# Two-layer conditioned linear attention on 8 cores: biases of q and of the output moved from TensorE products to seeded PSUM and the residual, film steps to GpSimd, one q copy to VectorE

**Profiler page.** One profiled execution on the slowest core, in us unless ns is written; L12 is line 12 of the kernel. 1 busy time (PEld: TensorE's weight loads), 2 busy tenths in 40 slices (PEclk: granted clock), 3 DMA queues, 4 the chain that ended last, 5 costly groups with the idle time before them and its releaser, 6 DMA issues.

```text
span 141.4 us, 2378 instructions; the slowest of 8 cores (138.5 to 141.4 us)
## 1 busy us (share of the span) xinstructions
PE 132.3 (94%) x882; PEld 108.2 (77%) x882; DVE 98.4 (70%) x206; ACT 75.3 (53%) x152; POOL 67.8 (48%) x86
## 2 busy tenths in 40 slices
PE   7957999999999999979999999999999999799992
PEld 7955677866888779856687888768778899686791
DVE  0319894765969996999879855369239967999431
ACT  4144479944549183566665679507370132855920
POOL 7436659949509999511556314910068001014530
PEclk9995999999999999999999999989999999999999
DMA  3899999999876948298920000044000000000322
GB/s 82 120 245 322 264 342 326 324 284 277 240 227 163 261 173 252 51 287 205 308 89 0 0 0 0 0 140 161 1 5 2 0 0 0 0 0 5 123 88 85
DMA packets 10539, 19.27 MB, mean 136 GB/s; under 512 B 1048, under 2 KB 1432, under 8 KB 10528
## 3 DMA queue, kind: packets, MB, share of 16 engines
q1 hardware_dynamic: 10528, 19.13, 46.3%
HBM read 18.08 MB, written 1.05 MB: 135 GB/s over the span
## 4 chain that ended last, share of the span: by engine, by line
PE 68%; DMA 11%; ACT 9%; DVE 5%; POOL 3%; issue 1%; SPq 1%; DVEq 0%; ACTq 0%
PE psum_w L383 37%; PE psum_k L383 12%; PE psum_t L390 6%; DMA x_rows<-in_x 6%; DMA raw_weights<-in_L_cond_film_out_W 5%; PE psum_k L510 4%; PE psum_t L522 3%; PE psum_k L497 2%; ACT turned L1007 2%; POOL w_low_k L1118 2%; PE psum_w L368 2%; PE psum_k L450 1%; ACT qT L1000 1%; ACT turned L967 1%; ACT turned_high L1013 1%
## 5 line engine op out<-in xcount | busy, mean ns | idle before, releaser
L967 ACT ACTIVATE turned<-psum_t,params 128x128 f32<-128x128 f32 x32 | 12.1, 457 | 9.5 <-PE psum_t L390 7.5
L1103 POOL TENSOR_TENSOR y_rstd<-y_var,minus_half 128x1 f32<-128x1 f32 x8 | 4.5, 562 | 25.4 <-DVE y_var L840 25.4
L1007 ACT ACTIVATE turned<-psum_t,film_shift,film_scale 128x128 f32<-128x128 f32 x32 | 12.1, 459 | 7.7 <-PE psum_t L390 7.7
L1118 POOL TENSOR_TENSOR w_low_o<-raw_weights,w_high_o 128x512 fp32r<-128x512 f32 x8 | 10.4, 1323 | 11.4 <-ACT w_high_o L955 11.4
L776 DVE SCALAR_TENSOR_TENSOR film_shift_rows<-raw_weights,emb_cols,film_shift_rows 128x512 f32<-128x512 f32 x14 | 13.9, 992 | 0.5
L1118 POOL TENSOR_TENSOR w_low_q<-raw_weights,w_high_q 128x512 fp32r<-128x512 f32 x8 | 10.6, 1358 | 7.1 <-ACT w_high_q L955 5.0
L980 ACT ACTIVATE v<-psum_w,v_mask 128x512 f32<-128x512 f32 x8 | 5.5, 689 | 15.7 <-PE psum_w L383 15.7
L383 PE MATMUL psum_k<-w_high_k,turned_high 128*128 128x512 f32 x32 | 10.9, 440 | 2.5 <-DVE turned_high L630 2.4
L1118 POOL TENSOR_TENSOR w_low_k<-raw_weights,w_high_k 128x512 fp32r<-128x512 f32 x7 | 9.4, 1364 | 6.1 <-ACT w_high_k L955 5.5
L1098 POOL TENSOR_TENSOR x_rstd<-x_var,minus_half 128x1 f32<-128x1 f32 x8 | 5.7, 710 | 11.9 <-DVE x_var L620 10.4
L996 ACT ACTIVATE q<-q 128x512 f32<-128x512 f32 x8 | 5.0, 631 | 11.8 <-DVE q L731 11.8
(11 more groups left out here) (135 smaller groups left out, 330.9 us busy)
## 6 DMA issues: line engine op xcount, KB each, us to landing
raw_weights<-in_L_cond_film_emb_W SPq DMA_DIRECT2D x4, 1024.0 KB, 15.6
raw_weights<-in_L_cond_W_emb SPq DMA_DIRECT2D x4, 1024.0 KB, 8.6
raw_weights<-in_L_cond_Wv SPq DMA_DIRECT2D x2, 1024.0 KB, 8.3
raw_weights<-in_L_cond_Wq SPq DMA_DIRECT2D x2, 1024.0 KB, 11.4
x_rows<-in_x SPq DMA_DIRECT2D x4, 256.0 KB, 7.9
raw_weights<-in_L_cond_Wk SPq DMA_DIRECT2D x4, 256.0 KB, 8.4
raw_weights<-in_L_cond_Wk SPq DMA_DIRECT2D x1, 1024.0 KB, 8.2
raw_weights<-in_L_cond_film_out_W SPq DMA_DIRECT2D x1, 1024.0 KB, 7.8
```

The lines of the kernel that those rows point to most:

```text
L967: act.activation(turned[:, t, c, :], first_xT(c) if first else psum_t[:, t % 2, c, :], ACT.Identity, scale=params[:, layer, LN_SCALE + c:L ...
L1007: act.activation(turned[:, t, c, :], psum_t[:, t % 2, c, :], ACT.Silu, scale=film_scale[:, layer, c:c + 1], bias=film_shift[:, layer, c:c ...
L1118: pool.tensor_tensor(w_low[m][:, c, :], slot[:, c, :], w_high[m][:, c, :], ALU.subtract)\
```

**Starting point.**

| | value |
|---|---|
| time, median of 2 | 145.07 us (144.5 to 145.65) |
| profiled execution | 143.17 us, span of its slowest core 141.4 us |
| spans of the cores | 138.5 to 141.4 us |
| TensorE products busy | 132.3 us, 94% of the span |
| TensorE weight loads busy | 108.2 us, 77% |
| VectorE busy | 98.4 us, 70% |
| ScalarE busy | 75.3 us, 53% |
| GpSimd busy | 67.8 us, 48% |
| share of TensorE in the chain that ended last | 68% |

**Reference program.**

```python
xn = layernorm(x, norm_scale, norm_bias)            # x: 8 x 512 x 512
q = softmax((xn @ Wq + bq) by head, axis=-1)        # over the columns of a head
k = softmax(masked(xn @ Wk + bk) by head, axis=rows)
v = masked(xn @ Wv + bv) by head
att = einsum('bhse,bhsd->bhed', k, v)
y = einsum('bhtd,bhed->bhte', q, att)
scale, shift = split(silu(emb) @ film_emb_W + film_emb_b)
h = layernorm(y, film_norm_scale, film_norm_bias) * (1 + scale) + shift
x = x + (silu(h) @ film_out_W + film_out_b)
```

**Change tried.** The q biases are no longer multiplied in: ScalarE writes a bias tile, spread over all 128 rows, into the PSUM bank, and the twelve products add to it. The output bias is added by VectorE to the residual rows. For layer 0 the spread tiles are made by two products of a one-row matrix of ones with a bias row, and copied to SBUF by ScalarE; for layer 1 a spread tile is loaded. VectorE takes the attention matrix straight from PSUM. The film scale and shift are made by GpSimd in six steps. The q copy of tile 3 goes from ScalarE to VectorE, TensorE's order in the q stage changes, and the two transpose banks are swapped. One warm-up group is dropped, and the last chunk of the first K weights is loaded ahead of x tile 2.

```diff
-WARM_UP = (15, 6, 4)
-EARLY, MIDDLE = 2, CHUNKS
-BIASED = [(Q, 0), (Q, 1), (O, 0), (O, 1)]
-BIAS_LOW_ROW = P // 2
+WARM_UP = (15, 6)
+EARLY, MIDDLE, LATE = 2, CHUNKS, 2 * CHUNKS
+BIASED = [(Q, 0), (O, 0), (Q, 1), (O, 1)]
...
-        bias_selector = sb("bias_selector", [P, len(BIASED), P], F32R)
+        bias_rows = k_exp[0:1, 0:2, :]
+        bias_spread = sb("bias_spread", [P, len(BIASED), DIM])
...
         film_scale_psum = psum_t[:, 0, :, :]
-        film_shift_psum = w_bank(O, 0).rearrange("p (c n) -> p c n", c=CHUNKS)
+        film_shift_psum = psum_t[:, 0, :, :]
+        def turn_bank(t):
+            return (t + 1) % 2
...
+            load_first_k(3)
             load_x(2)
-            load_first_k(3)
             load_x(3)
...
-                    load_biases()
+                    sp.dma_start(bias_v[:, :], a["bias_v"]).then_inc(bias_v_loaded, 16)
+                if RAW_ORDER[n] == ("weights", 1, Q):
+                    sp.dma_start(bias_spread[:, 2:4, :].rearrange("p n d -> p (n d)"), a["bias_spread_1"])\
+                      .then_inc(bias_loaded, 16)
...
-                bias_first = m in (Q, O)
                 passes = [(turned_high, w_high), (turned_high, w_low), (turned_low, w_high)]
                 if (layer, t) == (0, 0) and m in (K, V):
                     passes[1:] = passes[:0:-1]
...
                     for c in range(CHUNKS):
                         if between and n * CHUNKS + c in between:
                             between[n * CHUNKS + c]()
-                        if bias_first and n == 0 and c == 0:
-                            pe.matmul(bank[:, columns], bias_selector[:, BIASED.index((m, layer)), :],
-                                      alternating(bias_split[:, :])[:, columns.start // 2:columns.stop // 2, :],
-                                      start=True, stop=False)
-                            if m == O and t:
-                                pe.wait_ge(g_high_ready, (TILES - 1) * layer + t)
                         if n == 0 and first_high:
                             pe.wait_ge(first_high[0], first_high[1] + c + 1)
                         if t == 0 and lhs is turned_high:
...
                                 pe.wait_ge(w_low_ready[m], low_count(m, layer, c))
                         pairs = alternating(rhs[m][:, c, :])[:, columns.start // 2:columns.stop // 2, :]
                         mm = pe.matmul(bank[:, columns], lhs[:, t, c, :], pairs,
-                                       start=(not bias_first and c == 0 and n == 0),
-                                       stop=(c == CHUNKS - 1 and n == 2))
+                                       start=(m != Q and c == 0 and n == 0),
+                                       stop=(c == CHUNKS - 1 and n == 2), skip_group_check=(m == Q))
...
-                elif t == 0:
+                elif t == 1:
                     pe.wait_ge(film_added, 2 * layer + 1)
-                turn(t % 2, q, t, qT_psum)
+                if t == TILES - 1:
+                    pe.wait_ge(film_added, 2 * layer + 2)
+                turn(turn_bank(t), q, t, qT_psum)
...
-                if t == 0:
-                    pe.wait_ge(bias_selector_ready, 1)
-                    pe.wait_ge(bias_split_step, 2)
-                w_bank_free(layer, Q, t)
+                pe.wait_ge(q_seeded, nth(layer, t))
                 product(w_bank(Q, t), Q, layer, t, None, between=between).then_inc(q_psum, 1)
             def project_out(layer, t, between=None):
                 w_bank_free(layer, O, t)
-                if t == 0:
-                    pe.wait_ge(film_added, 2 * (layer + 1))
+                if t:
+                    pe.wait_ge(g_high_ready, (TILES - 1) * layer + t)
...
-                w_bank_free(layer, O, 0)
+                pe.wait_ge(qT_ready, nth(layer, 1))
                 pe.wait_ge(film_weighted, EMB_CHUNKS * (layer + 1))
                 for c in range(CHUNKS):
                     mm = pe.transpose(film_shift_psum[:, c, :], film_shift_rows[:, c * P:(c + 1) * P], ident[:, :])
                 mm.then_inc(film_summed, 1)
+            def spread_bias(n):
+                pe.wait_ge(bias_rows_loaded, 16)
+                pe.matmul(psum_w[:, n, :], ones[:, :], bias_rows[:, n, :], start=True, stop=True)\
+                  .then_inc(bias_spread_psum, 1)
...
-                    warm_up(WARM_UP[2])
-                    project_k(0, 0, {EARLY: lambda: turn_x(0, 1)})
+                    spread_bias(0)
+                    project_k(0, 0, {EARLY: lambda: turn_x(0, 1), CHUNKS - 1: lambda: spread_bias(1)})
...
+                    pe.wait_ge(bias_copied, 2)
...
+                project_q(layer, 1)
                 turn_film(layer)
-                project_q(layer, 1)
                 turn_q(layer, 0)
                 project_q(layer, 2)
                 attend(layer, 0)
                 turn_q(layer, 1)
-                project_q(layer, 3)
+                project_q(layer, 3, {LATE: lambda: (turn_film_shift(layer), turn_q(layer, 2))})
                 attend(layer, 1)
-                turn_q(layer, 2)
-                turn_film_shift(layer)
                 attend(layer, 2)
+                turn_y(layer, 0)
                 turn_q(layer, 3)
-                turn_y(layer, 0)
                 attend(layer, 3)
...
-                dve.tensor_copy(att_sums[:, :, :], att_sum[:, :, width:width + SUMS]).then_inc(att_step, 1)
+                dve.tensor_tensor(weighted, bias_v_of(layer),
+                                  att_sum[:, :, width + 1].unsqueeze(2).to_broadcast([P, CHUNKS, width]), ALU.mult)\
+                   .then_inc(att_step, 1)
+                dve.reciprocal(att_scale[:, :], att_sum[:, :, width]).then_inc(att_step, 1)
                 dve.wait_ge(att_step, steps + 1)
-                dve.tensor_tensor(weighted, bias_v_of(layer),
-                                  att_sums[:, :, 1].unsqueeze(2).to_broadcast([P, CHUNKS, width]), ALU.mult)\
+                dve.tensor_tensor(att_sum[:, :, 0:width], weighted, att_sum[:, :, 0:width], ALU.add)\
                    .then_inc(att_step, 1)
-                dve.reciprocal(att_scale[:, :], att_sums[:, :, 0]).then_inc(att_step, 1)
-                dve.wait_ge(att_step, steps + 2)
-                dve.tensor_tensor(weighted, weighted, att_sum[:, :, 0:width], ALU.add).then_inc(att_step, 1)
-                dve.wait_ge(att_step, steps + 4)
+                dve.wait_ge(att_step, steps + 3)
                 dve.wait_ge(att_zeros_ready, ATT_ZERO_PIECES)
                 att = att_of[layer]
                 if layer:
                     for h in range(P // width):
                         at = slice(h * width, (h + 1) * width)
-                        mm = dve.tensor_tensor(att[at, :, at], weighted[at], scale[at], ALU.mult)
+                        mm = dve.tensor_tensor(att[at, :, at], att_sum[at, :, 0:width], scale[at], ALU.mult)
...
-                    dve.tensor_tensor(att_first[:, :, :], weighted, scale, ALU.mult).then_inc(att_built, 1)
+                    dve.tensor_tensor(att_first[:, :, :], att_sum[:, :, 0:width], scale, ALU.mult)\
+                       .then_inc(att_built, 1)
...
-            def make_film(layer):
+            def add_film_shift(layer):
                 dve.wait_ge(film_summed, layer + 1)
                 dve.tensor_reduce(film_sums[:, 1, :], film_shift_psum, AX_X, ALU.add).then_inc(film_added, 1)
-                steps = FILM_STEPS * layer
-                scale, shift_ = film_scale[:, layer, :], film_shift[:, layer, :]
-                def param(r):
-                    return params[:, layer, r:r + CHUNKS]
-                dve.wait_ge(params_loaded, 16)
-                dve.wait_ge(film_added, 2 * layer + 2)
-                dve.tensor_tensor(scale, film_sums[:, 0, :], param(FILM_EMB_BIAS), ALU.add).then_inc(film_step, 1)
-                dve.wait_ge(film_step, steps + 1)
-                dve.scalar_tensor_tensor(out=shift_, in0=scale, scalar=1.0, in1=param(FILM_BIAS),
-                                         op0=ALU.add, op1=ALU.mult).then_inc(film_step, 1)
-                dve.wait_ge(film_step, steps + 2)
-                dve.scalar_tensor_tensor(out=scale, in0=scale, scalar=1.0, in1=param(FILM_SCALE),
-                                         op0=ALU.add, op1=ALU.mult).then_inc(film_step, 1)
-                dve.tensor_tensor(shift_, shift_, film_sums[:, 1, :], ALU.add).then_inc(film_step, 1)
-                dve.wait_ge(film_step, steps + 4)
-                dve.tensor_tensor(shift_, shift_, param(FILM_EMB_BIAS + CHUNKS), ALU.add).then_inc(film_step, 1)
             def divide_y(layer, t):
...
                 dve.tensor_tensor(turned_low[:, 0, :, :], turned[:, 0, :, :], turned_high[:, 0, :, :], ALU.subtract)\
                    .then_inc(g_low_ready[0], 1)
+            def bias_residual(layer, t):
+                if t == 0:
+                    if layer:
+                        dve.wait_ge(bias_loaded, 16)
+                    else:
```

(155 more changed lines are left out.)

3 lines of the change are left out of this document (removed).

**Outcome.** Run time went up by 1.2%.

| | before | after |
|---|---|---|
| median | 144.2 us (22 runs, 142.28 to 145.65) | 145.41 us (23 runs, 144.13 to 152.9) |
| ratio to before | | 1.0116, 95% interval 1.0081 to 1.0152 |
| profiled execution, span | 143.17 us, 141.4 us | 146.59 us, 144.8 us |
| TensorE products busy | 132.3 us, 94% | 132.3 us, 91% |
| VectorE / ScalarE / GpSimd busy | 98.4 / 75.3 / 67.8 us | 97.7 / 79.4 / 68.0 us |

What follows compares the result with a forecast made beforehand. TensorE, busy in 94% of the span, was taken to bound the kernel. Savings of 0.5 us in layer 0 and 1.6 us in layer 1 summed to 2.1 us less: 143.0 us, range 140.6 to 145.3.

Steps and rivals of the forecast that it cites:

- the two one-row products: Start of the kernel: the first stands in for warm-up products, the second falls beside a 0.60 us wait; counted as nothing.
- the predicted bubble: Layer 0, TensorE at q tile 2, seeded behind the exponential: about 2 us, eating what the q stage saves there.
- four residual additions: VectorE, each layer: about 0.69 us each; in layer 0 the attention sums come about 1.6 us later, in layer 1 nothing is delayed.
- the stage's gain: Q stage, layer 0: saving from removed bias products, eaten by the bubble, leaving about 0.5 us from out tiles 2 and 3.
- the last attend: Layer 1, attend 3: begins about 1.1 us earlier, by moving the q copy and taking film steps from VectorE.
- the bias products of out tiles 2 and 3: Out stage: their removal from TensorE saves about 0.5 us in each layer.
- seeds and additions holding up every q tile: Strongest way to slower: 0.69 us for each of eight q tiles, 5.5 against 2.6 us saved, 148.0 us; slower by over 2%: 0.06.

**Why the prediction was wrong.**

**The main cause of the measured outcome is TensorE's clock in the start.** The prediction counted nothing for the two one-row products that spread the biases over 128 rows: the first was to stand in for warm-up products, the second to fall beside a wait. As to their own length that was right. On the one core of the profiled execution whose clock did not fall, the start took 4.6 us from the transposes of x tile 1 to those of x tile 2, as before. On the seven others it took 6.0 to 8.2 us: the granted clock fell to 0.5 (1.2 GHz), on six of them around the second product and on the seventh ahead of it, and stayed there for 3.4 to 10.2 us, just where the K products follow each other without a wait and each takes twice as long. Before, it fell in the start on two cores, for 3.4 us. With only these products put into the kernel before, in place of its four warm-up products, it became 1.65% slower (0.85 to 2.46%), with a fall on six cores. With the same products made over 128 rows in the changed kernel, equally long, the fall went away on all but one core, and the time came to 143.09 us, 0.42% under before (0.86% under to 0.02% over) instead of 1.16% over it. This is the step that failed: the sum weighed a one-row product by its duration and its place, put its cost at nothing, and took the clock as given.

What of the exchange counts is settled only in part. Making the products 128 rows high was enough, without any warm-up. Putting the four warm-up products back and leaving the products at one row also kept the clock on seven of eight cores, in one trace. So, as far as one trace shows it, a one-row product does not bring the clock down by itself; it does not hold the clock as the full products did. The waits say the same. In the four kernels with full products at this place (the one before, the changed one with the warm-up products for the one-row ones, and two with 128-row products) the clock fell in the start on 5 of 32 cores, each time with 1.9 us or more of waits just ahead. In the three with one-row products and no warm-up products ahead it fell on 18 of 24, and on three of these TensorE had not waited at all since its first product.

The Trainium skill ("TensorE: Matmul & The Clock Gate", section "What's actually happening") says that a gate sets TensorE's clock by how busy the engine has been recently. Near 60 us this case's traces agree: behind a wait of about 2.2 us the clock fell on three of four cores of the changed kernel, and on 17 of 28 in all kernels with that wait; with the wait at 0.3 us it fell on 1 of 16. In the start the busy time that the profile shows does not tell it: on core 4, 12.00 us of 12 were busy, with the clock at 0.54 and 0.61 in the last eight, against 10.55 of 12 before at the full clock.

**Layer 0's q stage: the predicted bubble did not come, another did.** The forecast was that four residual additions would delay the attention matrix by 1.6 us and make a bubble of about 2 us at the second q transposes, which would eat the stage's gain and leave 0.5 us. The additions took 2.49 us, all before the attention sums ended, and VectorE still waited about 0.3 us for the sums. The forecast had read VectorE's wait ahead of the sums, 1.17 us, on the slowest core; on six of the eight cores before it was 1.90 to 2.33 us. The attention matrix, taken straight from PSUM, was ready 2.2 us after VectorE began on it, against 4.1 before, and TensorE showed no wait in the stage up to the y transposes. The variance of y tile 0 came about 1.0 us earlier, counted from the attention sums (13.5 us against 14.5 in the median of cores 4 to 7 before, 14.1 to 14.9). That gain ended in GpSimd's queue. There the low parts of the weights begin 0.6 us later, behind the seeds that ScalarE writes first, and the film scale takes 1.2 us among the low parts of O. So the factor of y tile 0 began 17.7 us after the sums, against 16.1 before, and up to 4.1 us after its variance. With this factor moved to the front of GpSimd's order the y transposes came at 17.0 us in place of 18.9, layer 0's second half took 31.5 us against 32.7 before, and the kernel measured 143.71 us, 1.0% less than the changed one. The wait had a second price: on three cores of the profiled execution it let the clock fall near 60 us, for up to 2.0 us more.

**Layer 1: the sign was right, the size was too large.** Expected were 1.6 us, 1.1 at the last attend and 0.5 from the bias products of out tiles 2 and 3. Measured were 0.7 us from the attention sums to the end, 37.3 against 38.0. All of it is at the last attend, which began 19.6 us after the sums against 20.3; it still waited 0.8 us, now for VectorE's copy. The copy had itself waited for TensorE, whose transposes of q tile 3 now stand behind those of y tile 0:

```profile
126.45 0.69 DVE L844 COPY qT<-psum_t 128x512 f32<-128x512 f32 x1 [0.34 <-PE psum_t L382]
```

The bias products of the out tiles gave next to nothing. Out tile 2 and the first half of out tile 3 took 4.32 us before, with 0.33 us of bias products in them (0.22 and 0.11), and they take 4.32 us without; only the last one, 0.11 us in the second half of out tile 3, shows as a gain. The low part of the gated y tile 3 comes from GpSimd, and the products now wait 0.2 us for it:

```profile
PE psum_w L375 <- POOL turned_low L1124: 0.2, 1, 0.2
```

**The sum, put right.** The forecast took 2.1 us off a time before of 145.07 us, the median of two executions; over 22 it is 144.2 us, and the changed kernel takes 145.41. It also called nearly the whole chain of waits from 20 us on TensorE's products; they are 96 of its 119 us, with 9.4 us of ScalarE, 7.8 of a load and 5.0 of VectorE between them. Over the timed runs, cores whose mean granted clock was 1.0 had spans of 139.5 us before and 138.7 after, 0.6% less; of the changed kernel's cores only 7 of 128 ran so, of before's 74 of 184. The mean granted clock of all cores was 0.970 after and 0.995 before. The change does shorten the work, by less than the 1.5% of the forecast. What makes it slower are the falls, and the metric takes the slowest of eight cores. With both places mended, full-row products in the start and the factor first, it measured 140.65 us, 1.5% under before (0.9 to 2.2%), with spans of 137.3 us at the full clock.

The kernel did become slower, but not by the way that the prediction named, seeds and additions holding up every q tile: in neither layer is a seed or an addition among TensorE's waits.

**What to carry to other kernels.**

Where the start of a kernel keeps TensorE's clock up with idle products, do not weigh what replaces them by its time alone: one-row products as long as 128-row ones did not hold the clock here; look at the granted clock of every core, since one core with a fall sets the time of eight. Before small steps are moved to an engine because it is idle on average, look at what stands behind them in its queue: here film steps of 1.2 us and low parts of weights stood between a variance and the factor that TensorE waited for. A product taken off TensorE is worth its duration only as long as the operand of the next one is already there.

**What the runs showed of the hardware that was not expected.**

- A one-row fp32 product of 512 columns (two instructions) took 1.12 us, a 128-row one 1.02: the rows left out saved no time. With them the clock fell to 0.5 on seven of eight cores of the changed kernel and on six of eight of the kernel before that had them added; with 128 rows on one of eight, and on two of eight of the kernel before as it was.
- The clock fell while no wait of TensorE showed in the stretch: core 4 was busy for 12.00 us of 12, core 2 for 14.00 of 14.
- The falls of the changed kernel cost 1.4 to 3.5 us in the start, read from the stretch of x tiles (6.0 to 8.2 us against 4.6), and falls near 60 us cost 0.9 to 2.3 us (33.6 to 35.0 against 32.7). With the two falls of the kernel before, the stretch of x tiles took 4.6 and 5.7 us.
- An attention matrix of 128x128, read and written in PSUM by VectorE, took 2.2 us in the changed kernel against 4.1 us through SBUF before; 1.25 us of both are the transposes at its end. In the kernel before, the two steps with all operands in SBUF took 1.28 and 0.94 us with GpSimd at work on the low parts of weights beside them, and the step between them, with one operand in PSUM, took 0.29 us beside the same work (core 4):

```profile
40.91 1.28 DVE L744 TENSOR_TENSOR k_max<-bias_v,att_sums 128x128 f32<-128x128 f32 x1
...
42.22 0.29 DVE L749 TENSOR_TENSOR k_max<-k_max,psum_k 128x128 f32<-128x128 f32 x1
42.54 0.94 DVE L760 TENSOR_TENSOR att_first<-k_max,att_scale 128x128 f32<-128x128 f32 x1
```

On core 5, where the first of them began just ahead of GpSimd (at 40.16 us against 40.17), it took 0.29 us. After, the last step reads PSUM and takes 0.29 us with GpSimd at work. So in these traces a step was slow only with both: operands in SBUF alone, and a GpSimd subtraction already under way.
